# Sums of squares of q and k: from VectorE's reductions to ScalarE's squares, head by head

## The chip, the cores and the metric

The kernel runs on the 8 cores of one Trainium2 chip. Each core takes one sequence of the batch and computes it alone; the cores do not talk to each other. A core has the engines PE (matrix products), DVE (VectorE), ACT (ScalarE), POOL (GpSimd) and SP, which here only issues transfers. The engines run side by side, each through its own instructions in order, and wait for each other by semaphores. The metric is the device time of the slowest core in microseconds.

## The reference, cut to what matters

The network is a state-space layer, a feed-forward part with local attention (two layers deep), a linear-attention layer and a last part with experts. The change concerns the local attention:

```python
q, k, v = jnp.split(h @ wqkv, 3, axis=-1)           # 8 heads of 64 each
def l2norm(t):
    return t / jnp.clip(jnp.linalg.norm(t, axis=-1, keepdims=True), 1e-12)
...
q = l2norm(q) * qs
k = l2norm(k) * ksc
q, k = rotary_xpos(q, k)                             # products with cos and sin tables
o = local_attention(q, k, v)                         # windows of 128, softmax
x = x + o @ wo
```

Per row and head the kernel needs the sum of the squares of 64 numbers of q, and the same of k.

## The kernel before, in words

**Two stages.** `stage_one` computes the state-space layer and the attention with its feed-forward part, interleaved; `stage_two` the rest. Only stage one is touched; it takes about the first 290 us. A core has 512 rows, in 4 tiles of 128; with 2 layers that makes 8 attention tiles, the list `ATT`. They are numbered here from 0 to 7.

**One tile.** For each engine the program writes out by hand what it does in a tile, and no scheduler changes it. In tile g the engines do the attention of that tile, prepare q, k and v of the tile after it (`ahead`), and run the feed-forward hidden layer of the tile two before (`behind`, from tile 2 on). In between lie the scans of the state-space layer: four half rows a tile, at points A to D.

- PE: scores, the q product of the next tile, transposes of the probabilities of pairs 0 and 1, the v product, transposes of pairs 2 and 3, the k product, the hidden layer, transposes of the widened sums, probabilities times values, the down product, the transposes of the next q and k, and the output product.
- ACT (`attention` in the scalar block): eight exponentials with accumulated sums (`exps`), `square` of the next q, copies of the transposed probabilities (`take` 0 and 1), the copy of v, two decays, `take` 2, an inverse deviation, `square` of the next k, `take` 3, the widened sums, two decays, the gelus with a table load on either side, the inverse norms (which read the sums of squares), then copies of the turned sums, q and k.
- DVE (`attention` in the vector block): the four maxima, two scans, then `rotate` of q, the state products, statistics, two scans, `rotate` of k, `least_squares` (a clamp of the sums from below), two scans, the gate products (`hidden`), and so on.
- POOL: `scale_qk` adds the two halves of the rotation and multiplies them by the inverse norms; around it the rows of the state-space layer.

**Rotation.** `rotate` makes three DVE instructions: the sine product from the PSUM bank into `qk`, the sum of the squares over each head from `sq` into `ssq`, and the cosine product from the bank into `sq`, where the squares stood. The squares come from ACT, one instruction of 512 columns for q and one for k. In the trace `sq` is called one_scratch and `ssq` one_ssq. ACT's square must be complete before the sine product starts (semaphore `sq_ready`).

**Banks.** The attention's products share four PSUM banks in rotation (`block_products`). PE claims a bank by waiting until its product of four places before is emptied. The transposes of pair 2 so wait for the bank of q, which DVE's cosine product empties; the bank of the product of probabilities and values waits for the first gate products.

Of the kernel before, what the change touches and what calls it, by code (L numbers as in the profile page):

```python
# [22 lines left out]
ACT = mybir.ActivationFunctionType  # L23
ALU = mybir.AluOpType
AX = mybir.AxisListType.X
# [4 lines left out]
NT = L // P  # L30
# [7 lines left out]
DEPTH, NH, DH, WIN = 2, 8, 64, 128  # L38
# [172 lines left out]
ATT = [(l, t) for l in range(DEPTH) for t in range(NT)]  # L211
# [24 lines left out]
def block_products():  # L236

    def hidden(l, t):
        return [(("h", l, t, b), "dve") for b in range(HIDDEN_BANKS)]

    out = [(("hT", 0, t), "act") for t in range(NT)]
    out += [(("q", 0, 0), "dve"), (("k", 0, 0), "dve"), (("v", 0, 0), "act"), (("BCR",), "act")]
    out += [(("qT", 0, 0), "act"), (("kT", 0, 0), "act")]
    for g, (l, t) in enumerate(ATT):
        ahead = ATT[g + 1] if g + 1 < TILES else None
        out += [(("hT",) + ahead, "act")] if ahead and ahead[0] else []
        out += [(("s", l, t, p), "act") for p in range(PAIRS)]
        out += [(("q",) + ahead, "dve")] if ahead else []
        out += [(("pT", l, t, p), "act") for p in range(2)]
        out += [(("v",) + ahead, "act")] if ahead else []  # L250
        out += [(("pT", l, t, p), "act") for p in range(2, PAIRS)]
        out += [(("k",) + ahead, "dve")] if ahead else []
        out += hidden(*behind(g)) if behind(g) else []
        out += [(("rb", l, t), "act"), (("oT", l, t), "dve")]
        out += [(("down",) + behind(g), "dve")] if behind(g) else []
        out += [(("qT",) + ahead, "act"), (("kT",) + ahead, "act")] if ahead else []
        out += [(("nT",) + ATT[g - 1], "act")] if g else []
        out += [(("wo", l, t), "dve")]
    out += hidden(1, 2) + [(("down", 1, 2), "dve"), (("nT", 1, 3), "act")] + hidden(1, 3) + [(("out", 1), "dve"), (("down", 1, 3), "dve")]
    return out  # L260
# [10 lines left out]
def stage_one(nc, ctx, block, ps, mem, w, consts):  # L271
    def sb(name, shape, dt=F32):
        return mem.new("one_" + name, shape, dt)

    def sem(name):
        return ctx.enter_context(nc.semaphore("one_" + name))
# [13 lines left out]
    cols, at = {}, 0  # L290
    for name, n in (("norm_w", HC), ("norm_b", HC), ("in_b", 2 * IC), ("conv_b", IC), ("dt_b", IC),
# [19 lines left out]
    qk = sb("qk", [P, 2, FI])  # L311
# [13 lines left out]
    sq = sb("scratch", [P, 2, L])  # L325
# [5 lines left out]
    ssq = sb("ssq", [P, 2, NH])  # L331
# [33 lines left out]
    FB = Banks(block_products(), [ps[:, i, :] for i in range(FFN_BANKS)], sem("blk_filled"),  # L365
               {"act": sem("blk_act_emptied"), "dve": sem("blk_dve_emptied")})
# [17 lines left out]
    sq_ready = sem("sq_ready")  # L384
# [1 line left out]
    rnorm_ready = sem("rnorm_ready")  # L386
    qk_ready = sem("qk_ready")
    rotated = sem("rotated")
    sums_ready = sem("sums_ready")
    smax_ready = sem("smax_ready")  # L390
    rinv_ready = sem("rinv_ready")
    rwide_ready = sem("rwide_ready")
# [35 lines left out]
    for l in range(DEPTH):  # L428
# [10 lines left out]
        for part in range(2):  # L439
            at, b1 = (2 * l + part) * UC, w["L0_ffn_b1"][l, part * HID:(part + 1) * HID]  # L440
# [354 lines left out]
    def _(act):  # L795
        def run(out, src, func, **kw):
            tables.hold(func)
            return nc.scalar.activation(out, src, func, **kw)  # L798
# [101 lines left out]
        def square(l, t, i):  # L900
            g = l * NT + t
            bank = FB.filled(act, ("qk"[i], l, t))
            if g:
                act.wait_ge(rotated, g)
            run(sq[:, i, :], bank, ACT.Square).then_inc(sq_ready, 1)

        def values(l, t):
            free(run(vv[:, (l * NT + t) % 3, :], FB.filled(act, ("v", l, t)), ACT.Copy), FB)
# [5 lines left out]
        def attention(l, t):  # L914
# [24 lines left out]
            if ahead:  # L939
                square(*ahead, 0)  # L940
# [10 lines left out]
            if ahead:  # L951
                square(*ahead, 1)
# [78 lines left out]
        inverse_root(rstd[:], var[:], opening["var"], 2, rstd_ready)  # L1031
        ssm_inputs()
        square(0, 0, 0)
        square(0, 0, 1)
        values(0, 0)
# [23 lines left out]
    def _(dve):  # L1059
# [3 lines left out]
        def tt(out, a, b, op):  # L1063
            return nc.vector.tensor_tensor(out, a, b, op)  # L1064
# [110 lines left out]
        def rotate_sin(l, t, i):  # L1175

            g = l * NT + t
            name = "qk"[i]
            bank = FB.filled(dve, (name, l, t))
            dve.wait_ge(sq_ready, 2 * g + i + 1)  # L1180
            if g:
                FB.filled(dve, (name + "T",) + ATT[g - 1])
            if t == 0:
                dve.wait_ge(rope_ready, l + 1)
            swapped = bank.rearrange("p (h s d) -> p h s d", h=NH, s=2)[:, :, ::-1, :]
            sin = split3(rope[:, l, 2 * i + 1, t, :], 2).unsqueeze(1).to_broadcast([P, NH, 2, DH // 2])
            tt(qk[:, i, :].rearrange("p (h s d) -> p h s d", h=NH, s=2), swapped, sin, ALU.mult)

        def rotate_cos(l, t, i):

            heads = FB.bank(("qk"[i], l, t)).rearrange("p (h d) -> p h d", h=NH)
            cos = rope[:, l, 2 * i, t, :].unsqueeze(1).to_broadcast([P, NH, DH])
            dve.wait_ge(sums_ready, 2 * (l * NT + t) + i + 1)
            tt(sq[:, i, :].rearrange("p (h d) -> p h d", h=NH), heads, cos, ALU.mult).then_inc(FB.emptied_sem["dve"], 1)

        def rotate(l, t, i):
            rotate_sin(l, t, i)
            square_sums(l, t, i)
            rotate_cos(l, t, i)

        def square_sums(l, t, i):
            dve.wait_ge(sq_ready, 2 * (l * NT + t) + i + 1)
            nc.vector.reduce_sum(ssq[:, i, :], sq[:, i, :].rearrange("p (h d) -> p h d", h=NH), AX)\  # L1203
                .then_inc(sums_ready, 1)

        def least_squares(l, t):
            dve.wait_ge(sums_ready, 2 * (l * NT + t) + 2)
            nc.vector.tensor_scalar(ssq[:], ssq[:], 1e-24, None, ALU.max).then_inc(ssq_ready, 1)

        def attention(l, t):  # L1210
# [12 lines left out]
            if ahead:  # L1223
                rotate(*ahead, 0)
# [6 lines left out]
            if ahead:  # L1231
                rotate(*ahead, 1)
                least_squares(*ahead)
# [93 lines left out]
        for i in range(2):  # L1327
            rotate(0, 0, i)
        least_squares(0, 0)
        loads_done(dve, "window")  # L1330
        nc.vector.tensor_copy(window[:], window_table).then_inc(masks_ready, 1)
# [853 lines left out]
def program(nc, aps, result):  # L2185


    with ExitStack() as ctx:
        mem = Memory(nc)
        ps = ctx.enter_context(nc.psum_tensor("ps", [P, 8, 512], F32))  # L2190
        block = ctx.enter_context(nc.Block())
        first, later = stage_one(nc, ctx, block, ps, mem, aps, aps["shape_constants"])
        stage_two(nc, ctx, block, ps, first, later, result)
# [28 lines left out]
```

## Time and profile before

| | before |
|---|---|
| median of 3 runs | 461.83 us (460.32 to 463.55) |
| profiled execution, time | 462.05 us |
| profiled execution, span of the slowest core | 460.3 us (the cores lie between 452.7 and 460.3) |
| busy over the span: PE, DVE, ACT, POOL | 410.3, 302.6, 259.9, 243.6 us |
| chain that ended last, by engine | PE 70%, DVE 13%, ACT 8%, issue 3%, DMA 3%, POOL 2% |

The busy time of an engine is the time in which it executed; its share of the span is an average over stages with different limits. The chain goes back from the last instruction, at each step to what released it, so it names the work that the end waited for. PE, DVE, ACT and POOL are as above; PEld is the loading of weights into PE, and SPq the issuing of transfers by SP.

### The profile page before, as it was taken

To read this page: it belongs to the slowest core of one execution; us is meant where nothing else is said; L and a number is where in the kernel's file an instruction comes from. 1 tells how busy PE (TensorE), PEld (TensorE's weight loads), DVE (VectorE), ACT (ScalarE), POOL (GpSimd) and SP (SyncE) were. 2 spreads that over 40 slices of the span, in tenths; PEclk is the share of its full clock that TensorE was granted. 3 is DMA by queue.
4 is the path that set the end of the run, shared out by engine and by line. 5 is a ranking of instruction groups with operands and counts; after the bars stand their busy time and mean duration, and the time that the engine had idled before them with its cause. 6 is when DMAs were issued, how large, how long until landed. Compare 5 with 4: busy or idle time off the path is not lost.

```text
span 460.3 us, 6553 instructions; the slowest of 8 cores (452.7 to 460.3 us)
## 1 busy us (share of the span) xinstructions
PE 410.3 (89%) x2334; PEld 274.3 (60%) x2334; DVE 302.6 (66%) x509; ACT 259.9 (56%) x592; POOL 243.6 (53%) x140
## 2 busy tenths in 40 slices
PE   0699978689999889999986879998999999999997
PEld 0344435457768576767765767445455445877785
DVE  4392578989899999989958896720678105533321
ACT  1368755758687777868656766333387442343122
POOL 0194038497798999699788964226312004312420
PEclk9999898989999999999997979999999999999999
DMA  6878712001013101004148253000000000000000
GB/s 144 217 204 190 211 57 61 27 22 37 9 38 140 36 23 36 25 30 65 8 123 280 75 187 93 1 0 1 0 1 1 0 0 1 0 1 13 13 1 23
DMA packets 29350, 27.53 MB, mean 60 GB/s; under 512 B 14359, under 2 KB 24166, under 8 KB 29318
## 3 DMA queue, kind: packets, MB, share of 16 engines
q1 hardware_dynamic: 29318, 27.11, 21.8%
q8 instruction: 19, 0.31, 0.3%
q14 instruction: 13, 0.11, 0.1%
HBM read 25.50 MB, written 0.56 MB: 57 GB/s over the span
## 4 chain that ended last, share of the span: by engine, by line
PE 70%; DVE 13%; ACT 8%; issue 3%; DMA 3%; POOL 2%; SPq 1%; DVEq 0%; ACTq 0%; POOLq 0%
PE ps L1691 35%; PE ps L545 30%; DVE one_st L1140 3%; PE ps L554 2%; DMA one_xs<-one_xf 2%; PE ps L664 1%; DMA one_xs<-in_L_attn_x 1%; DVE one_scratch L1064 1%; DVE one_ssq L1203 1%; DVE one_qk L1064 1%; ACT L181 1%; PE ps L1699 1%; DVE one_hid L1299 1%; ACT one_dt L798 1%; DVE one_xs L1079 1%
## 5 line engine op out<-in xcount | busy, mean ns | idle before, releaser
L1388 POOL TENSOR_TENSOR one_st<-one_brow,one_xa 128x1024 f32<-128x1024 f32 x32 | 75.2, 2355 | 11.4 <-DMA one_brow<-rows_b 7.5
L1140 DVE TENSOR_TENSOR_SCAN one_st<-ps,one_st 128x512 f32<-128x512 f32 x64 | 74.5, 1206 | 1.8 <-POOL one_st L1388 1.8
L1403 POOL TENSOR_TENSOR one_y<-one_y,one_st 128x1024 f32<-128x1024 f32 x29 | 68.5, 2362 | 3.8 <-DVE one_st L1064 3.8
L545 PEld LDWEIGHTS ps<-one_hid,one_w 128*128 128x128 f32 (+1 forms) x384 | 46.0, 189 | 4.7 <-issue 2.2
L545 PE MATMUL ps<-one_hid,one_w 128*128 128x128 f32 (+1 forms) x384 | 47.9, 286 | 0.9 <-ACT one_hid L798 0.9
L545 PE MATMUL ps<-one_wqkv,one_hT 128*128 128x512 f32 x96 | 46.5, 610 | 2.4 <-ACT one_sm L798 2.4
L798 ACT ACTIVATE ps<-one_dt 128x512 f32<-128x512 f32 x64 | 36.4, 602 | 6.9 <-DVE one_st L1140 6.9
L1373 POOL TENSOR_TENSOR one_qk<-one_qk,one_scratch 128x1024 f32<-128x1024 f32 x8 | 18.9, 2360 | 34.0 <-DVE one_scratch L1064 34.0
L181 ACT ACT_TABLE_LOAD x26 | 33.4, 1283 | 5.8 <-PE ps L1691 3.9
L798 ACT ACTIVATE one_sm<-ps,one_nmax 128x256 f32<-128x256 f32 (+1 forms) x64 | 27.7, 457 | 14.0 <-DVE one_nmax L1216 14.0
L1064 DVE TENSOR_TENSOR one_st<-one_st,ps 128x1024 f32<-128x1024 f32 x29 | 35.1, 1211 | 0.2
L2134 POOL TENSOR_TENSOR two_vt<-two_v,two_decay_k 128x1024 f32<-128x1024 f32 x3 | 6.6, 2206 | 47.1 <-PE ps L1691 29.8
L2134 POOL TENSOR_TENSOR two_ogg<-two_og,two_gate 128x512 f32<-128x512 f32 x8 | 10.1, 1273 | 39.5 <-DVE two_og L1978 39.5
L1216 DVE TENSOR_REDUCE one_nmax<-ps 128x2 f32<-128x512 f32 (+1 forms) x32 | 18.4, 619 | 15.3 <-PE ps L545 15.1
L545 PEld LDWEIGHTS ps<-one_wqkv,one_hT 128*128 128x128 f32 x96 | 17.5, 195 | 17.4 <-issue 13.5
L545 PE MATMUL ps<-one_w,one_hid 128*128 128x256 f32 (+2 forms) x96 | 25.0, 403 | 2.0 <-DVE one_hid L1299 2.0
L545 PEld LDWEIGHTS ps<-one_w,one_hid 128*128 128x128 f32 (+2 forms) x96 | 17.4, 195 | 8.0 <-issue 3.7
L664 PEld LDWEIGHTS ps<-one_ident,one_sm 128*128 128x128 f32 x112 | 12.5, 141 | 15.1 <-DVE one_scratch L1064 9.5
L1378 POOL TENSOR_TENSOR one_qk<-one_qk,one_rnorm 128x1024 f32<-128x1024 f32 x8 | 15.3, 1909 | 10.5 <-ACT one_rnorm L798 10.2
L545 PE MATMUL ps<-one_wo,one_oT 128*128 128x256 f32 x64 | 18.3, 438 | 2.1 <-ACT one_kT L798 1.7
L545 PE MATMUL ps<-one_hid,one_vv 128*64 128x128 f32 x224 | 15.7, 297 | 4.9 <-DVE one_hid L1299 4.9
L664 PE MATMUL ps<-one_ident,one_sm 128*128 128x128 f32 x112 | 15.7, 277 | 4.6 <-DVE one_scratch L1064 3.7
(220 smaller groups left out, 873.7 us busy)
## 6 DMA issues: line engine op xcount, KB each, us to landing
one_brow<-rows_b SPq DMA_DIRECT2D x16, 256.0 KB, 3.6
one_wqkv<-in_L_ffn_wqkv SPq DMA_DIRECT2D x2, 1536.0 KB, 9.7
one_w<-in_L_ffn_w SPq DMA_DIRECT2D x2, 1364.0 KB
one_w<-in_L_ffn_w SPq DMA_DIRECT2D x2, 640.0 KB
one_in_w<-in_L_attn_in_w SPq DMA_DIRECT2D x1, 1024.0 KB, 7.9
one_wo<-in_L_ffn_wo SPq DMA_DIRECT2D x2, 512.0 KB, 9.6
two_wq<-in_L_attn_Wq SPq DMA_DIRECT2D x1, 1024.0 KB, 7.0
two_w1t<-in_W_turned SPq DMA_DIRECT2D x1, 1024.0 KB, 15.7
```

The source lines that it names most:

```text
L181: self.nc.scalar.preload_act_table_set(self.now)
L545: return pe.matmul(out, lhsT, rhs, start=first, stop=last)
L664: last = pe.transpose(bank[:, h, k, :], sm[:, p, h, k * P:(k + 1) * P], ident)
L798: return nc.scalar.activation(out, src, func, **kw)
L1064: return nc.vector.tensor_tensor(out, a, b, op)
L1140: nc.vector.tensor_tensor_scan(s, decay[:, i % 2, :], s, 0.0, ALU.mult, ALU.add).then_inc(scanned, 1)
L1216: nc.vector.tensor_reduce(nmax[:, p, :], bank[:, :, lo:], AX, ALU.max, negate=True)\
L1373: nc.gpsimd.tensor_tensor(qk[:], qk[:], sq[:], ALU.add).then_inc(rotated, 1)
L1388: nc.gpsimd.tensor_tensor(st[:, slot:slot + 2, :], row, xa[:, 2 * half:2 * half + 2, :], ALU.mult)\
L1403: nc.gpsimd.tensor_tensor(rows, rows, st[:, slot:slot + 2, :], ALU.add).then_inc(y_added, 1)
L1691: return pe.matmul(out, lhsT, rhs, start=first, stop=last)
L2134: return nc.gpsimd.tensor_tensor(out, a, b, op)
```

## The change

ACT now squares q and k head by head: eight instructions of 64 columns for each of the two, in place of one of 512, and each leaves the sum of its squares in one column of `ssq`. DVE's reduction is gone, and with it its semaphore `sums_ready`; the clamp waits for ACT's `sq_ready` instead, and the cosine product follows the sine product at once. ACT gets a wait more ahead of the squares, for the turned q or k of the tile before. The sine product still waits for the squares.

```diff
         def square(l, t, i):
             ...
             if g:
                 act.wait_ge(rotated, g)
-            run(sq[:, i, :], bank, ACT.Square).then_inc(sq_ready, 1)
+                FB.filled(act, ("qk"[i] + "T",) + ATT[g - 1])
+            for h in range(NH):
+                at = slice(h * DH, (h + 1) * DH)
+                last = run(sq[:, i, at], bank[:, at], ACT.Square, accum_out=ssq[:, i, h:h + 1])
+            last.then_inc(sq_ready, 1)
...
             cos = rope[:, l, 2 * i, t, :].unsqueeze(1).to_broadcast([P, NH, DH])
-            dve.wait_ge(sums_ready, 2 * (l * NT + t) + i + 1)
             tt(sq[:, i, :].rearrange("p (h d) -> p h d", h=NH), heads, cos, ALU.mult).then_inc(FB.emptied_sem["dve"], 1)
 
         def rotate(l, t, i):
             rotate_sin(l, t, i)
-            square_sums(l, t, i)
             rotate_cos(l, t, i)
 
-        def square_sums(l, t, i):
-            dve.wait_ge(sq_ready, 2 * (l * NT + t) + i + 1)
-            nc.vector.reduce_sum(ssq[:, i, :], sq[:, i, :].rearrange("p (h d) -> p h d", h=NH), AX)\
-                .then_inc(sums_ready, 1)
-
         def least_squares(l, t):
-            dve.wait_ge(sums_ready, 2 * (l * NT + t) + 2)
+            dve.wait_ge(sq_ready, 2 * (l * NT + t) + 2)
```

On ACT, tile 3 before, from the exponentials (into one_sm) over the square of q, the copies of probabilities (one_hid), v (one_vv), decays (into ps), and the square of k to the widened sums (one_turned) and the next decays:

```order
L798 ACTIVATE one_sm,one_rsum<-ps,one_nmax 128x256 x8
L798 ACTIVATE one_scratch<-ps 128x512
L798 ACTIVATE one_hid<-ps 128x2x256 x2
L798 ACTIVATE one_vv<-ps 128x512
L798 ACTIVATE ps<-one_dt 128x512 x2
L798 ACTIVATE one_hid<-ps 128x2x256
L798 ACTIVATE one_rstd<-one_var 128x1
L798 ACTIVATE one_rstd<-one_rstd 128x1
L798 ACTIVATE one_scratch<-ps 128x512
L798 ACTIVATE one_hid<-ps 128x2x256
L798 ACTIVATE one_turned<-one_rsum 128x256 x2
L798 ACTIVATE ps<-one_dt 128x512 x2
```

The same place of the changed kernel, on the same engine:

```order
L797 ACTIVATE one_sm,one_rsum<-ps,one_nmax 128x256 x8
L797 ACTIVATE one_scratch,one_ssq<-ps 128x64 x8
L797 ACTIVATE one_hid<-ps 128x2x256 x2
L797 ACTIVATE one_vv<-ps 128x512
L797 ACTIVATE ps<-one_dt 128x512 x2
L797 ACTIVATE one_hid<-ps 128x2x256
L797 ACTIVATE one_rstd<-one_var 128x1
L797 ACTIVATE one_rstd<-one_rstd 128x1
L797 ACTIVATE one_scratch,one_ssq<-ps 128x64 x8
L797 ACTIVATE one_hid<-ps 128x2x256
L797 ACTIVATE one_turned<-one_rsum 128x256 x2
L797 ACTIVATE ps<-one_dt 128x512 x2
```

Nothing changes its place; the two squares have become eight instructions each, which write one_ssq as well.

On DVE, tile 3 before, from the rotation of q (sine product into one_qk, sum, cosine product into one_scratch) to that of k and the clamp:

```order
L1064 TENSOR_TENSOR one_qk<-ps,one_rope 128x512
L1203 TENSOR_REDUCE one_ssq<-one_scratch 128x8
L1064 TENSOR_TENSOR one_scratch<-ps,one_rope 128x512
L1064 TENSOR_TENSOR one_st<-one_st,ps 128x1024
L1070 BN_STATS one_stat<-one_xs 128x6
L1073 BN_AGGR one_mv<-one_stat 128x2
L1075 TENSOR_SCALAR one_var<-one_mv 128x1
L1140 SCALAR_TENSOR_TENSOR one_st<-ps,one_st 128x512 x2
L1064 TENSOR_TENSOR one_qk<-ps,one_rope 128x512
L1203 TENSOR_REDUCE one_ssq<-one_scratch 128x8
L1064 TENSOR_TENSOR one_scratch<-ps,one_rope 128x512
L1208 TENSOR_SCALAR one_ssq<-one_ssq 128x16
```

The same place of the changed kernel:

```order
L1067 TENSOR_TENSOR one_qk<-ps,one_rope 128x512
L1067 TENSOR_TENSOR one_scratch<-ps,one_rope 128x512
L1067 TENSOR_TENSOR one_st<-one_st,ps 128x1024
L1073 BN_STATS one_stat<-one_xs 128x6
L1076 BN_AGGR one_mv<-one_stat 128x2
L1078 TENSOR_SCALAR one_var<-one_mv 128x1
L1143 SCALAR_TENSOR_TENSOR one_st<-ps,one_st 128x512 x2
L1067 TENSOR_TENSOR one_qk<-ps,one_rope 128x512
L1067 TENSOR_TENSOR one_scratch<-ps,one_rope 128x512
L1204 TENSOR_SCALAR one_ssq<-one_ssq 128x16
```

The two reductions are gone and the rest keeps its order.

## Rows read from the trace of the kernel before

**Rows 1.** Busy time by stage, tile 5: stretch, length, engines, granted clock, DMA share

```profile
175.90:201.70 25.80, 24.98 (x184) 18.66 (x183) 24.10 (x38) 19.93 (x52) 21.73 (x10) 1.00 0.09 27
```

**Rows 2.** Chain that ended last, q half of tile 5: start, us, what

```profile
183.48 0.60 DVE one_ssq L1203
184.10 0.70 DVE one_scratch L1064
```

**Rows 3.** Timeline, ACT, tile 5: start, us, engine, line, operation [idle before <-releaser]

```profile
178.39 0.47 ACT L798 ACTIVATE one_sm<-ps,one_nmax 128x256 f32<-128x256 f32 x1 [1.36 <-DVE one_nmax L1216]
...
181.55 0.51 ACT L798 ACTIVATE one_sm<-ps,one_nmax 128x256 f32<-128x256 f32 x1
...
182.00 0.64 ACT L798 ACTIVATE one_scratch<-ps 128x512 f32<-128x512 f32 x1
...
182.48 1.13 ACT L798 ACTIVATE one_hid<-ps 128x512 f32<-128x512 f32 x2
...
184.36 0.60 ACT L798 ACTIVATE one_vv<-ps 128x512 f32<-128x512 f32 x1 [0.75 <-PE ps L545]
```

**Rows 4.** Timeline, DVE and PE, tile 5: sine product of q, transposes of pairs 2, 3

```profile
182.84 0.64 DVE L1064 TENSOR_TENSOR one_qk<-ps,one_rope 128x512 f32<-128x512 f32 x1
...
184.85 1.09 PE L664 MATMUL ps<-one_ident,one_sm 128*128 128x128 f32 x8 [0.53 <-DVE one_scratch L1064]
```

**Rows 5.** Timeline, ACT: first and last exponential of tile 4; an accumulated square, stage two

```profile
152.50 0.37 ACT L798 ACTIVATE one_sm<-ps,one_nmax 128x128 f32<-128x128 f32 x1 [1.20 <-DVE one_nmax L1216]
...
154.91 0.40 ACT L798 ACTIVATE one_sm<-ps,one_nmax 128x128 f32<-128x128 f32 x1
...
257.88 0.42 ACT L798 ACTIVATE two_uT<-two_vbasis 128x256 f32<-128x256 f32 x1
...
258.30 0.21 ACT L798 ACTIVATE two_rate<-two_rate 128x24 f32<-128x24 f32 x1
```

**Rows 6.** One line's instructions: VectorE's sums, ns min/median/max, first and last start

```profile
L1203 DVE TENSOR_REDUCE one_ssq<-one_scratch x16: 668/676/677, 34.4 to 215.3; 128x8 f32<-128x512 f32 x16
```

**Rows 7.** Timeline, k half of tile 5: ACT, DVE, PE and POOL

```profile
187.69 0.60 ACT L798 ACTIVATE one_scratch<-ps 128x512 f32<-128x512 f32 x1 [0.56 <-PE ps L545]
...
188.84 0.67 DVE L1064 TENSOR_TENSOR one_qk<-ps,one_rope 128x512 f32<-128x512 f32 x1
...
190.82 2.33 DVE L1140 TENSOR_TENSOR_SCAN one_st<-ps,one_st 128x512 f32<-128x512 f32 x2
...
191.71 1.14 ACT L798 ACTIVATE one_in_w<-ps,one_col 128x128 f32<-128x128 f32 x4
...
193.06 1.61 DVE L1299 SCALAR_TENSOR_TENSOR one_hid<-ps,one_col,one_in_w 128x128 f32<-128x128 f32 x6
...
193.81 1.73 PEld L545 LDWEIGHTS ps<-one_hid,one_vv 128*64 128x64 f32 x32 [0.17 <-DVE one_hid L1299]
...
195.69 1.90 POOL L1378 TENSOR_TENSOR one_qk<-one_qk,one_rnorm 128x1024 f32<-128x1024 f32 x1 [2.44 <-ACT one_rnorm L798]
...
198.69 1.09 PE L554 MATMUL ps<-one_ident,one_qk 128*128 128x128 f32 x8
```

**Rows 8.** Timeline, opening and tiles 0 and 1: ACT and PE

```profile
29.50 0.60 ACT L798 ACTIVATE one_scratch<-ps 128x512 f32<-128x512 f32 x1 [0.36 <-PE ps L545]
...
32.93 0.60 ACT L798 ACTIVATE one_vv<-ps 128x512 f32<-128x512 f32 x1 [1.12 <-PE ps L545]
...
60.92 3.59 PE L545 MATMUL ps<-one_dt,one_mean_w 128*16 128x512 f32 x8 [1.14 <-DVE one_dt L1115]
...
93.98 1.24 PE L554 MATMUL ps<-one_ident,one_qk 128*128 128x128 f32 x8 [3.23 <-POOL one_qk L1378]
```

**Rows 9.** Timeline, DVE, tile 4: the clamp of the sums

```profile
164.09 1.25 DVE L1208 TENSOR_SCALAR one_ssq<-one_ssq 128x16 f32<-128x16 f32 x1
```

**Rows 10.** Busy time by stage: 4 us of tile 1 after PE's wait

```profile
94.00:98.00 4.00, 4.00 (x16) 3.47 (x17) 3.25 (x3) 2.97 (x6) 4.00 (x2) 0.60 0.00 0
```

**Rows 11.** Timeline, DVE, tile 7: statistics, waiting for shifted rows

```profile
240.25 0.43 DVE L1070 BATCH_NORM_STATS2 one_stat<-one_xs 128x6 f32<-128x256 f32 x1 [4.59 <-DMA one_xs<-one_xf]
```

## What the change will do to the time: a prediction

> **What bounds the kernel now.** The profiled execution took 462.05 us, 460.3 of them span; the median of the three timed runs is 461.83, so I make the sum against 462.05. All 16 squares and their sums lie in the first half, the last sum at 215.3 [rows 6], so I read that half tile by tile. The busy time by stage of tile 5, one of four alike, has 24.98 us of PE and 24.10 of DVE in 25.80 us, but only 19.93 of ACT and 21.73 of POOL [rows 1]. Two engines are nearly full, and ACT looks like the one with room. But a share is an average, so next I read the chain of waits, to see which DVE work PE is held by. At the q half of tile 5 it runs through VectorE's sum (0.60), then the cosine product (0.70) [rows 2], and from there into PE's transposes of the second half of the probabilities [rows 4]. So the sum that the change takes out does stand on the path. Last I read ACT's own order: after the eighth exponential, at 182.00, comes the square of q, and 0.48 us later the copies that PE and DVE need [rows 3]. The square is done just before DVE's sine product starts at 182.84, and PE then waits 0.53 us for the cosine product [rows 4]. DVE is hardly held by the square today: that near tie is what the change disturbs.
>
> **What is removed.** 16 sums of 676 ns on DVE [rows 6]. Only the start of the next row counts: 183.48 to 184.10, about 0.6 us each on the path [rows 2]; together 10 us of DVE time, of which at most the seven q halves and part of the k halves could come off the end.
>
> **What is added.** Each square of 512 columns becomes eight of 64 columns, and each brings an accumulator read, as the exponentials show (two rows for each call in the trace). No row has this form, so I bound the price of a pair. Eight pairs of 256 columns start every 0.451 us (178.39 to 181.55, seven steps) [rows 3]; eight of 128 columns every 0.344 us (152.50 to 154.91) [rows 5]. That is 0.107 us per 128 columns, so a pair of 64 columns comes to 0.29. Those have a bias column as operand, which the squares have not. The one accumulated square without it, 256 columns in stage two, goes from 257.88 to the next row at 258.30, that is 0.42 [rows 5]; 192 columns fewer leave 0.26. I take 0.27, so eight take 2.16 us where one takes 0.48: **1.68 us more of ACT for each square**. The far ends: if a read hid completely, a pair would cost the spacing of plain copies, near 0.13 (0.48 less 448 columns at 0.84 ns, the slope above), and 0.56 us would be added; if the narrower form saved nothing against 128 columns, a pair would cost 0.344, and 2.27 us would be added.
>
> The Trainium skill (ScalarE: Activation LUTs, section What ACT_TABLE_LOAD costs) gives an ACTIVATE without pointer operands 186 ns plus 0.833 ns a column, of which 93 ns overlap with the next; for 64 columns that is 146 ns, an estimate that puts no price on the read. By it eight would take 1.17 us, 0.69 more than now. The 0.42 us at 256 columns [rows 5] is 0.11 above its 0.31, so the read does not look free.
>
> The added wait of ACT for the turned q of the tile before costs nothing: the scores that ACT has just taken the exponentials of were made from those turned rows.
>
> **The q half (tiles 2, 3, 5, 6).** Squares start at 182.00 and end at 184.16. DVE's sine product, which still waits for them, starts at 184.2 instead of 182.84: 1.36 late. Without the sum the cosine product follows it directly, so it ends 0.7 late (1.36 less 0.6 and a little). PE's transposes, already waiting for just this row [rows 4], start 0.7 late. The copies behind the squares on ACT are 1.68 late, but ACT waits 0.75 for the v product afterwards [rows 3], so ACT comes back to about 0.9 late and is again held by PE at the k product, where it waits 0.56 [rows 7].
>
> **The k half.** The square of k starts 0.7 late with PE. Everything behind it on ACT until the next wait is 0.7 + 1.68 = 2.4 late: the last copy of probabilities, the widened sums, two decays, the table load, the gelus. The first two gelus end at 191.71 + 0.57 = 192.28 now, and DVE takes them up at 193.06 [rows 7], so 0.78 of the 2.4 is covered and DVE's gate products start 1.6 late. DVE by its own work is no later: its scans start at 190.82 now [rows 7] and would start 1.5 late, held by the decays. PE's product of probabilities and values claims the bank that the first gate product empties and already waits 0.17 for it [rows 7]. So **a tile is 1.6 us longer**. Behind that, POOL's scaling of q and k, which waits 2.44 for the inverse norms [rows 7], is about 2.1 late, ending near 199.7; PE comes to it at 198.69 + 1.6 = 200.3, so it stays covered. Four such tiles: **6.4 us**.
>
> **The other places.** Opening: two squares from 29.50 end at 33.8, and the v copy behind them leaves at 32.93 now [rows 8]; SiLU and what follows shift by **0.9**. Tile 0: the step rates stand behind the square of q on ACT, and PE's mean waits 1.14 for DVE's clip of them [rows 8]: **1.7**, which also covers the later k half. Tile 1 (no gelus): PE waits 3.23 for POOL's scaled q and k [rows 8], which starts with the cosine product of k; that is 0.7 + 1.68 late, less the 0.6 sum and some 0.55 by which the square is ahead of DVE in the k half (187.69 + 0.60 against 188.84 in tile 5 [rows 7]): **1.15**. Tile 4: VectorE's clamp takes 1.25 us for its 16 columns [rows 9], so DVE stands there for something that is not ACT, and lateness ahead of it can vanish in it. Between 0 and 0.9 I take **0.4**. Given back: in tile 7 DVE waits 4.59 for rows that queue behind weight loads [rows 11]; these loads keep most of their distance to the start of tile 6, so a longer tile 6 shortens this wait: **-1.1**.
>
> Sum: 0.9 + 1.7 + 1.15 + 6.4 + 0.4 - 1.1 = 9.45, so 462.05 + 9.45 = **471.5 us**. A pair at 0.26 gives 470.5, at 0.29 474; at 0.344 the squares cost 2.27, each of the four tiles 2.8 and the sum is 16, or 478.
>
> **The rivals.**
> *Reads that hide.* If the accumulator read costs no time, 0.56 us is added per square: less than the 0.86 that waiting and the sum are worth at the q half, and less than the 0.78 covered at the k half. The loop gains about 0.3 in four tiles, tile 0 loses 0.6: 461.5 us. Against it: 0.42 and 0.45 for 256 columns, where a copy would need 0.27. The skill's price above, without a read, leads here too.
> *VectorE's relief decides (faster).* Place: the q half, PE's wait for the cosine product. If the eight squares end before DVE arrives at 182.84, the 0.6 us sum comes straight off seven tiles: 462.05 - 4.2 = 457.9. That needs eight within 0.84 us, 0.105 a pair, and it breaks even near 0.17. For it: the sum is on the chain [rows 2]. Against: no pair in the trace starts closer than 0.34.
> *The clock falls.* PE gets two gaps in a tile, about 1.2 and 1.0 us. After the 3.23 us wait of tile 1 the granted clock was 0.60 for 4 us [rows 10], between its two levels, 1.2 and 2.4 GHz. If the new gaps did the same, some 1.4 us a tile would be lost in four tiles: 477. Against: tile 5 holds its clock at 1.00 through the waits it has now [rows 1].
>
> **How the numbers follow.** Forecast 75%, between 466.5 and 478 with the unsure pair price and what the covers hide; clock 13% at 477; hidden reads 7% at 461.5; relief 5% at 457.9. The range 466.5 to 478 leaves out hidden reads, relief and a little of the first two. About 1% (4.6 us) is what a measurement here can tell from no change. Faster is the relief, 0.05; same is hidden reads and the low edge of the forecast, 0.09; slower the rest, 0.86.
>
> **What would show it.** Right: the sums gone, DVE about 10 us less busy; 128 squares of 64 columns and 128 reads on ACT, a pair every 0.27, 16 times 1.68 or some 27 us more of its time; DVE's sine products waiting for ACT's scratch; PE's wait at the second transposes up from 0.53 to about 1.2, and one of about 1 at the product with the values; tiles 2, 3, 5 and 6 near 27.4 us; PE's clock unchanged; the wait of tile 7 shorter. Wrong: pairs at 0.2 or less, or tiles no longer although ACT is late, which would mean that PE's banks or DVE had more slack than the rows show.

## The result, and the profile after

The changed kernel takes **467.37 us** (median of 4 runs, 466.26 to 467.87) against 461.66 (4 runs, 460.32 to 463.55) for the kernel before: a ratio (of the means) of **1.0117**, interval 1.0089 to 1.0146. The profiled execution took 466.26 us, 464.5 of them span. In some executions the cores of one die ran at a lower granted clock; the comparisons leave these out, and two of the runs below have no ratio for that reason.

The page of the changed kernel: the busy times, the first entries of the chain of waits, and three groups (busy us, mean ns | idle time before them and what ended most of it).

```profile
PE 412.2 (89%) x2334; PEld 274.9 (59%) x2334; DVE 293.9 (63%) x493; ACT 276.7 (60%) x832; POOL 244.0 (53%) x140
...
PE 64%; ACT 16%; DVE 8%; issue 5%; DMA 5%; POOL 1%; SPq 0%; DVEq 0%; ACTq 0%; POOLq 0%
...
L797 ACT ACTIVATE one_scratch<-ps 128x64 f32<-128x64 f32 x128 | 26.7, 259 | 4.2 <-PE ps L544 4.0
...
L797 ACT ACTIVATION_READ_ACCUMULATOR one_scratch<-ps 128x1 f32 x128 | 26.3, 245 | 0.0
...
L663 PE MATMUL ps<-one_ident,one_sm 128*128 128x128 f32 x112 | 15.7, 277 | 7.3 <-DVE one_scratch L1067 6.3
```

DVE has 8.7 us less work and ACT 16.8 more. DVE's share of the chain fell from 13% to 8%, and ACT's rose from 8% to 16%: the waiting moved from one helper of PE to the other. PE's own busy time is nearly the same (1.9 us more); the rest of what it lost, it lost in waits. Rows of the kernel before are from its slowest core, 3, and those of the changed kernel from its slowest, 0, unless another is named. Tile 5 by stage, the answer to [rows 1]:

```profile
178.63:205.26 26.63, 25.09 (x184) 18.72 (x182) 23.09 (x36) 21.83 (x82) 22.84 (x11) 1.00 0.12 26
```

It is 0.83 us longer, PE is busy as before, and the clock stays at 1.00 (2.4 GHz). The timeline of its q half, against [rows 3] and [rows 4] (start, us, engine, line, operation, idle time and releaser):

```profile
184.67 0.26 ACT L797 ACTIVATE one_scratch<-ps 128x64 f32<-128x64 f32 x1
184.78 0.25 ACT L797 ACTIVATION_READ_ACCUMULATOR one_scratch<-ps 128x1 f32 x1
...
184.87 0.27 ACT L797 ACTIVATE one_scratch<-ps 128x64 f32<-128x64 f32 x1
...
186.05 0.32 ACT L797 ACTIVATE one_scratch<-ps 128x64 f32<-128x64 f32 x1
...
186.24 1.19 ACT L797 ACTIVATE one_hid<-ps 128x512 f32<-128x512 f32 x2
186.54 0.69 DVE L1067 TENSOR_TENSOR one_qk<-ps,one_rope 128x512 f32<-128x512 f32 x1 [0.94 <-issue]
...
187.15 0.68 DVE L1067 TENSOR_TENSOR one_scratch<-ps,one_rope 128x512 f32<-128x512 f32 x1
...
187.89 1.09 PE L663 MATMUL ps<-one_ident,one_sm 128*128 128x128 f32 x8 [0.89 <-DVE one_scratch L1067]
```

Read the starts, not the durations, which overlap: pairs begin **0.196 us** apart (184.67 to 186.24 is eight), so the squares hold ACT for 1.57 us instead of 0.48: **1.09 more**. In the k half it is the same (190.73 to 192.32 below, 1.59, against 0.50 before). DVE's sine product follows 0.30 after ACT's next row has begun, and PE's wait goes from 0.53 to 0.89. The k half, against [rows 7]:

```profile
190.73 0.22 ACT L797 ACTIVATE one_scratch<-ps 128x64 f32<-128x64 f32 x1 [0.56 <-PE ps L544]
...
192.32 0.65 ACT L797 ACTIVATE one_hid<-ps 128x512 f32<-128x512 f32 x1
192.57 0.69 DVE L1067 TENSOR_TENSOR one_qk<-ps,one_rope 128x512 f32<-128x512 f32 x1 [0.60 <-PE ps L544]
...
195.90 1.62 ACT L797 ACTIVATE one_in_w<-ps,one_col 128x128 f32<-128x128 f32 x6
...
196.62 1.64 DVE L1295 SCALAR_TENSOR_TENSOR one_hid<-ps,one_col,one_in_w 128x128 f32<-128x128 f32 x6
197.29 1.73 PEld L544 LDWEIGHTS ps<-one_hid,one_vv 128*64 128x64 f32 x32 [0.60 <-DVE one_hid L1295]
```

The wait of the weight load for the first gate product goes from 0.17 to 0.60. These two waits, +0.36 and +0.43, are the whole 0.8 us of a tile.

Each tile's length can be read as the time from PE's first window product of a tile to that of the next. The medians of the eight cores, in us:

| tile | 0 | 1 | 2 | 3 | 4 | 5 | 6 |
|---|---|---|---|---|---|---|---|
| before | 25.54 | 24.10 | 25.85 | 26.22 | 25.35 | 25.85 | 25.66 |
| after | 27.46 | 24.70 | 27.37 | 26.65 | 25.27 | 26.65 | 26.46 |
| difference | +1.92 | +0.60 | +1.52 | +0.43 | -0.08 | +0.80 | +0.80 |

Together +6.0. Tile 0 begins at 46.67 instead of 46.95 (the cores differ among themselves by more), and from tile 7's start to the end it is some 0.8 us shorter.

### The profile page after: what moved, and what is told of

Its sections match the earlier page's. It is cut to its first block, busy times and chain, and to the rows that moved or that the text cites. A ratio compares the mean times of both kernels' runs of the same rounds, so it can differ in the third digit from the quotient of the medians.

```text
span 464.5 us, 6777 instructions; the slowest of 8 cores (459.8 to 464.5 us)
## 1 busy us (share of the span) xinstructions
PE 412.2 (89%) x2334; PEld 274.9 (59%) x2334; DVE 293.9 (63%) x493; ACT 276.7 (60%) x832; POOL 244.0 (53%) x140
## 4 chain that ended last, share of the span: by engine, by line
PE 64%; ACT 16%; DVE 8%; issue 5%; DMA 5%; POOL 1%; SPq 0%; DVEq 0%; ACTq 0%; POOLq 0%
PE ps L1687 34%; PE ps L544 25%; ACT one_scratch L797 4%; ACT one_sm L797 4%; PE ps L553 2%; ACT L181 2%; DMA one_xs<-one_xf 2%; PE ps L663 1%; DVE one_st L1143 1%; DVE one_scratch L1067 1%; DMA one_brow<-rows_b 1%; PE ps L1695 1%; DMA one_xs<-in_L_attn_x 1%; DVE one_hid L1295 1%; ACT one_dt L797 1%
## 5 line engine op out<-in xcount | busy, mean ns | idle before, releaser
L797 ACT ACTIVATE one_scratch<-ps 128x64 f32<-128x64 f32 x128 | 26.7, 259 | 4.2 <-PE ps L544 4.0
L544 PE MATMUL ps<-one_w,one_hid 128*128 128x256 f32 (+2 forms) x96 | 26.3, 419 | 2.0 <-DVE one_hid L1295 2.0
L797 ACT ACTIVATION_READ_ACCUMULATOR one_scratch<-ps 128x1 f32 x128 | 26.3, 245 | 0.0
```

The source lines that it names most:

```text
L544: return pe.matmul(out, lhsT, rhs, start=first, stop=last)
```

## The experiments

**The two halves apart.** DVE keeps its sum, and ACT its one square, in one of the two halves.

```diff
-            for h in range(NH):
-                ... accum_out=ssq[:, i, h:h + 1])
+            if i == 0:          # i == 1 in the second kernel
+                for h in range(NH):
+                    ... accum_out=ssq[:, i, h:h + 1])
+            else:
+                last = run(sq[:, i, :], bank, ACT.Square)
...
```

> ScalarE sums the squares of q only; VectorE sums those of k as before. Theory (eight pairs cost ACT 1.57 us, 1.09 more than one square, and only what the covers leave counts): in tiles 2, 3, 5, 6 the cosine product of q ends about 0.36 late and the rest follows, so each is 0.36 longer; tile 0 is about 1.1 longer, tile 1 about 0.4. Together about +3 us, ratio near 1.006. Rival one (a port collision and the clock in tiles 1 and 2 make up most of the 5.7 us): all or nothing, tiles 3, 5, 6 unchanged, tiles 1 and 2 together either as before or 2 us longer. Rival two (the k half alone costs): ratio 1.000.

> ScalarE sums the squares of k only; VectorE sums those of q as before. Theory: the gelus start 1.09 late, 0.78 of it is covered, so tiles 2, 3, 5, 6 are 0.3 longer each; tile 0 about 0.5 (1.09 less the 0.6 of the sum), tile 1 near 0. Together about +1.7 us, ratio near 1.0035. Rival one (collision and clock in tiles 1 and 2): tiles 3, 5, 6 unchanged. Rival two (the q half alone costs): ratio 1.000, or a little faster for the sum taken off.

Measured: q alone 1.0036 (1.0010 to 1.0062), tile 5 at 26.21; k alone 1.0050 (1.0019 to 1.0081), tile 5 at 26.29. In each the wait of PE in the half that was changed grows as it does in the changed kernel, and the other stays. Tile 5 with q alone, then with k alone (core 0 of each):

```profile
185.06 1.09 PE L664 MATMUL ps<-one_ident,one_sm 128*128 128x128 f32 x8 [0.90 <-DVE one_scratch L1071]
...
194.03 1.73 PEld L545 LDWEIGHTS ps<-one_hid,one_vv 128*64 128x64 f32 x32 [0.17 <-DVE one_hid L1308]
```

```profile
186.71 1.10 PE L664 MATMUL ps<-one_ident,one_sm 128*128 128x128 f32 x8 [0.53 <-DVE one_scratch L1071]
...
196.12 1.73 PEld L545 LDWEIGHTS ps<-one_hid,one_vv 128*64 128x64 f32 x32 [0.61 <-DVE one_hid L1308]
```

The halves cost 0.36 and 0.44 in tile 5, and 0.80 together: neither pays, and they do not interact there. The rivals fall. Two other tiles missed what was expected. In tile 3 q alone costs nothing and k alone 0.24, since DVE's clamp stands in the way (0.64 us before, 0.28 with q alone on core 3; next experiment). In tile 4, which neither expectation names, q alone costs 0.43 and k alone 0.50, while both together take 0.08 off; the account of tile 4 below says why.

**No sums at all.** ACT's single square stays, DVE's reductions are gone, and the sums of squares are a constant.

```diff
-            for h in range(NH):
-                ... accum_out=ssq[:, i, h:h + 1])
+            run(sq[:, i, :], bank, ACT.Square).then_inc(sq_ready, 1)
...
+        dve.memset(ssq[:], 1.0)
```

> No sums of squares at all: one square of 512 columns as before, VectorE's reduction left out, the sums are a constant. This is the most that VectorE's relief can be worth. Theory: the 0.6 us sum is on the path in the q half of seven tiles, where PE waited 0.53 for the cosine product, so 3.5 to 4.5 us faster, ratio near 0.991. Rival (the sums were hidden behind PE after all): ratio 1.000, then the removal was worth nothing and the 5.7 us are the whole price of the squares.

Measured: 0.9886 (0.9833 to 0.9940). Tiles 2 and 5 lose 0.73 and 0.72 us, and PE's wait at the second transposes is gone. So VectorE's sums did stand on the path, and about 1.1% (0.6 to 1.7) is what taking them away for nothing gives. Tiles 3 and 6 lose nothing (26.21 against 26.22, and 25.67 against 25.66), although their PE has lost the same wait. The reason stands in DVE's clamp of 16 columns behind the k half. The rows of tile 3 before, after, and without sums (POOL's row first; core 3 of the first two, core 1 of the third):

```profile
137.43 2.37 POOL L1388 TENSOR_TENSOR one_st<-one_brow,one_xa 128x1024 f32<-128x1024 f32 x1
...
139.18 0.64 DVE L1208 TENSOR_SCALAR one_ssq<-one_ssq 128x16 f32<-128x16 f32 x1
```

```profile
138.14 2.37 POOL L1384 TENSOR_TENSOR one_st<-one_brow,one_xa 128x1024 f32<-128x1024 f32 x1
...
139.99 0.55 DVE L1204 TENSOR_SCALAR one_ssq<-one_ssq 128x16 f32<-128x16 f32 x1
```

```profile
131.93 2.36 POOL L1382 TENSOR_TENSOR one_st<-one_brow,one_xa 128x1024 f32<-128x1024 f32 x1
132.22 2.09 DVE L1201 TENSOR_SCALAR one_ssq<-one_ssq 128x16 f32<-128x16 f32 x1
```

The clamp takes 0.16 or 0.17 us in tile 2 before. Here it ends within 0.03 us of POOL's row each time (139.80 and 139.82, 140.51 and 140.54, 134.29 and 134.31), whatever time it began. The Trainium skill (SBUF — State Buffer, section Who interferes with whom) says that a VectorE tensor_scalar in a two-port mode and GpSimd exclude each other for a whole instruction, and the one that issues second waits; the ends of these rows agree, though none shows the mode. A DVE that comes earlier only stands there longer, and PE waits for it at the gate products instead (1.02 us without sums, 0.29 before, on core 3). In tile 6 without sums the clamp takes 1.76 us, and there too it ends with POOL's row.

**Squares without reads.** The eight squares stay, without their accumulators, and no sum is computed.

```diff
-                last = run(sq[:, i, at], bank[:, at], ACT.Square, accum_out=ssq[:, i, h:h + 1])
+                last = run(sq[:, i, at], bank[:, at], ACT.Square)
...
+        dve.memset(ssq[:], 1.0)
```

> The changed kernel, whose eight squares of 64 columns per half are kept but without the accumulated sum, so without the eight accumulator reads; the sums are nowhere computed (their tile is filled with ones once). Theory (the read is what a pair costs over a plain copy; a start every 0.196 us becomes one every 0.14 or so, eight take 1.15, 0.65 us more than one square of 512, which is below the 0.7 that the q half and the 0.63 that the k half can take without cost): tiles 2, 3, 5 and 6 go back to about 25.6 to 25.9 us, and the kernel to 460.5 to 463, a ratio of 0.998 to 1.003. Rival (the number of instructions sets the price and the read only fills a gap between them): starts stay 0.196 apart and the time stays near 467, a ratio of 1.012.

Measured: 0.9988 (0.9964 to 1.0013), on a chip where the granted clock was 0.81 through tiles 2 and 3 (the kernel before took 474.3 to 476.9 us there). The q half of tile 5 on core 0, and that tile by stage on core 1, where it lies wholly at clock 1.00:

```profile
193.17 1.06 ACT L797 ACTIVATE one_scratch<-ps 128x64 f32<-128x64 f32 x8
...
194.00 1.20 ACT L797 ACTIVATE one_hid<-ps 128x512 f32<-128x512 f32 x2
...
194.31 0.69 DVE L1067 TENSOR_TENSOR one_qk<-ps,one_rope 128x512 f32<-128x512 f32 x1 [0.16 <-issue]
```

```profile
189.20:214.70 25.50, 25.04 (x185) 18.72 (x183) 23.38 (x36) 20.11 (x65) 22.27 (x10) 1.00 0.10 28
```

Eight squares take 0.83 us, 0.104 each (0.14 was expected), so the read is worth 0.09 of the 0.196: the reads cost 16 x 8 x 0.09 = 12 us of ACT, and the narrow squares alone another 6. Without the reads, and without DVE's sum, tile 5 is 25.5, 0.35 shorter than before and just under the 25.6 to 25.9 expected. The rival, that the number of instructions sets the price, falls.

**Both sums.** ACT's accumulated sums, and DVE's reductions at their old place as well, into a tile that nobody reads.

```diff
             rotate_sin(l, t, i)
+            nc.vector.reduce_sum(ssq2[:, i, :], ...).then_inc(sums_ready, 1)
             rotate_cos(l, t, i)
```

> The changed kernel, and beside ScalarE's accumulated sums also VectorE's 16 reductions as before, into a spare tile that nobody reads, at their old place between the sine and the cosine product. Theory (each reduction of 0.68 us stands on the path of its half, so taking them out did give something back, and the longer squares took more): both costs add up, the q half is some 0.6 us and the k half up to 0.6 us later than in the changed kernel; tile 5 comes to 27.5 to 28, and the kernel to 472 to 476, a ratio of 1.021 to 1.029. Rival (with the longer squares, VectorE waits anyway and the reductions lie in that wait, so that taking them out gave nothing): the time of the changed kernel, a ratio of 1.012.

> ScalarE's accumulated sums and VectorE's reductions into a spare tile together, once more: where it ran first, TensorE's granted clock was 0.81 in tiles 2 and 3, and it was 1.0172 of the kernel before with tile 5 at 27.55. Theory (each reduction stands on the path): where the clock holds 1.00, tiles 2, 3, 5 and 6 are all about 0.9 us longer than in the changed kernel, and the ratio is 1.020 to 1.027. Rival (tile 5 alone is affected): 1.015 to 1.018.

Measured: 1.0172 (1.0128 to 1.0216) on the chip with clock 0.81 in tiles 2 and 3, less than the 1.021 to 1.029 expected. The second run has no ratio; on the six cores whose tiles 3 and 5 lie at clock 1.00, tiles 2, 3 and 5 take 27.5 to 27.8 us, against 26.65 for tiles 3 and 5 after the change, as the theory has it. Tile 5 of the first run:

```profile
202.18 0.68 DVE L1203 TENSOR_REDUCE one_ssq<-one_scratch 128x8 f32<-128x512 f32 x1
...
203.64 1.09 PE L665 MATMUL ps<-one_ident,one_sm 128*128 128x128 f32 x8 [1.62 <-DVE one_scratch L1069]
```

PE's wait is 0.73 longer than after the change, and the tile 0.9. The reductions are on the path; the change did give that back, and it took more. Against the kernel before, whose wait is 0.53, the wait grows by 1.09, all of ACT's added time: with the sum kept, the q half has no room.

**Squares of q earlier.** With q alone on ACT, its squares go ahead of the last exponential, and DVE rotates q ahead of the reciprocal of the exponentials' sums.

```diff
                 for h in range(2):
+                    if ahead and (p, h) == (PAIRS - 1, 1):
+                        square(*ahead, 0)
                     last = run(sm[:, p, h, lo:2 * P], ..., ACT.Exp, ...)
...
-            if ahead:
-                square(*ahead, 0)
...
+            if ahead:
+                rotate(*ahead, 0)
             FB.emptied(dve, ("s", l, t, PAIRS - 1))
             nc.vector.reciprocal(rsum[:], rsum[:]).then_inc(rinv_ready, 1)
-            if ahead:
-                rotate(*ahead, 0)
```

> The kernel with only the sums of q on ScalarE (k's square and reduction as before the change), and the eight squares of q moved ahead of the last of the eight exponentials on ScalarE; VectorE takes the reciprocal of the exponentials' sums behind the rotation of q instead of ahead of it. Theory (what costs is that VectorE's sine product waits for the end of the squares): they end about 0.45 us earlier, which takes the 0.36 off tiles 2, 3, 5 and 6 that the q half alone had cost; tile 5 at or just under 25.85, tile 0 stays longer by 1.2 to 1.5; the kernel at 461.5 to 463, a ratio of 0.998 to 1.001. Rival (the copies behind the squares on ScalarE are what is late, and they are as late as without the move): nothing changes against q alone, a ratio of 1.0036, tile 5 at 26.2.

> The squares of q ahead of the last exponential, once more, as its first run has no comparison. There tile 5 took 26.7 us, 0.5 more than with q alone on ScalarE, and PE's k product waited 1.33 us for the last exponential, which then came behind the squares. Theory (the exponentials' end frees a bank that PE claims for the k product, so the squares only moved their delay from VectorE to PE): tile 5 at 26.7 again, tiles 2 and 3 at 26.7 too where the clock holds 1.00, a ratio of 1.005 to 1.009. Rival (the first run was disturbed): tile 5 at 25.8 to 26.2, a ratio of 0.999 to 1.0036.

Measured: no ratio in the first run (tile 5 at 26.68); in the second 1.0084 (1.0062 to 1.0106), tile 5 at 26.66. That is 0.45 worse than without the move. Tile 5 of the second run:

```profile
183.31 0.56 ACT L798 ACTIVATE one_sm<-ps,one_nmax 128x256 f32<-128x256 f32 x1
183.59 0.69 DVE L1071 TENSOR_TENSOR one_qk<-ps,one_rope 128x512 f32<-128x512 f32 x1 [0.59 <-issue]
...
184.10 1.96 PE L545 MATMUL ps<-one_wqkv,one_hT 128*128 128x512 f32 x4 [1.33 <-ACT one_sm L798]
```

DVE's sine product still follows ACT's next row by 0.28, but that row is now the last exponential, some 1.6 us later than it stood, and PE's v product (the expectation calls it the k product) waits 1.33 for it. Both theories of the first expectation fall; that of the second holds.

**Three heads of k.** In the kernel before, ACT sums three heads of k and squares the other five at once; DVE sums five.

```diff
...
+                for h in range(3):
+                    at = slice(h * DH, (h + 1) * DH)
+                    run(sq[:, i, at], bank[:, at], ACT.Square, accum_out=ssq[:, i, h:h + 1])
+                run(sq[:, i, 3 * DH:], bank[:, 3 * DH:], ACT.Square).then_inc(sq_ready, 1)
...
+            own = 3 * i
+            nc.vector.reduce_sum(ssq[:, i, own:], ...)
```

> The kernel before the change, in which three heads of k alone are squared with an accumulated sum on ScalarE and the other five in one square of 320 columns; VectorE's reduction of k has 320 columns instead of 512, that of q is as before. Theory (a pair takes 0.196 us, and the k half has some 0.63 us of room on ScalarE): ScalarE takes 3 x 0.196 + 0.32 = 0.91 us instead of 0.48, 0.43 more, inside the room; VectorE's reduction is 0.2 us shorter, of which PE can get back its wait of 0.17 for the first gate product; tile 5 at 25.65 to 25.75, the kernel 0.4 to 1 us faster, a ratio of 0.997 to 1.000. Rival (k's sums cost what ScalarE takes, with no room): tile 5 at 26.1, a ratio of 1.002 to 1.004.

Measured: 0.9993 (0.9973 to 1.0013), tile 5 at 25.84. ACT takes 0.93 us (185.78 to 186.71) and DVE's sum 0.2 less, as worked out; but the time does not move, and the 0.1 to 0.2 us that a tile should have gained do not come. The weight load for the first gate product:

```profile
191.90 1.73 PEld L545 LDWEIGHTS ps<-one_hid,one_vv 128*64 128x64 f32 x32 [0.17 <-issue]
```

The same 0.17, now put down to issue, though DVE's gate products begin 0.16 earlier in the tile: it was never DVE's, so there was nothing to gain in the k half. The rival (a loss) falls too: 0.45 us more of ACT is covered. No kernel tried beats the one before by more than its interval, but for the one without sums.

**Normalization first.** In tile 1 of the changed kernel DVE's normalization row (L1082) fell into POOL's scaling of q and k and took 1.99 us instead of 0.39. Moved ahead of the scans there, it starts before POOL does.

```diff
+            if g == 1:
+                norm_ends(*ATT[0])
             scans((l, t, "C"))
...
-            if g:
+            if g > 1:
                 norm_ends(*ATT[g - 1])
```

> The changed kernel, but in tile 1 VectorE normalizes the rows (one tensor_scalar) before the two scans of point C and not after them, so that it does not fall into POOL's scaling of q and k. If that collision (2.0 us where the same row took 0.39 before) costs time, tile 1 with tile 2 is about 1.5 us shorter than in the changed kernel and the ratio to before near 1.0085. If the delay is covered by PE's wait for POOL anyway, it stays at 1.0117.

```profile
88.97 0.41 DVE L1082 TENSOR_SCALAR one_xs<-one_xs,one_mv,one_rstd 128x256 f32<-128x256 f32 x1
```

Measured: 1.0103 (1.0039 to 1.0167), an interval that holds both forecasts, 1.0085 and 1.0117. The tiles say more: tiles 1 and 2 together take 51.5 us against 51.8 (medians of the eight cores, which differ by up to 3 us), not 1.5 less. The stall is gone, and PE's wait for POOL's scaled rows in tile 1 stays (2.27 us, 2.08 with the stall, on core 0). So most of the stall was covered.

**The changed kernel once more.**

> The changed kernel once more, beside the two others on one chip: a ratio of 1.0117 again, 1.009 to 1.015, tile 5 at 26.65, if nothing hangs on the chip that ran it first; where TensorE's granted clock is lower in tiles 2 and 3, PE is the bound there and the ratio is smaller, 1.005 to 1.009.

Measured: 1.0125 (1.0101 to 1.0149), tile 5 at 26.66.

Not tried: letting DVE's sine product start before the squares are done. ACT and DVE would then read one bank at once, and what that does is left open.

## Why the prediction was right, and where its terms were not

The forecast was slower, 471.5 us between 466.5 and 478.0; 467.37 lies inside, near its lower edge. Sign and mechanism held: ACT's longer squares hold DVE's sine product and the gelus, and PE waits twice a tile. The size was off by about half, and that the time still lies in the range is luck: two errors of opposite sign, the price of a pair and the room at the two halves, nearly cancelled. One sign that I had named for being wrong did come, "pairs at 0.2 or less". With the measured price my own working gives nothing in the opening, 1.1 in tile 0, 0.05 in tile 1 and 0.42 in each of the four like tiles, some 2.8 us before tiles 4 and 7: about 465 us, below the range. Other signs came at a smaller size: ACT got 16.8 us more and not 27, and PE's wait in tile 5 is 0.89 and not 1.2.

**The term that failed is the price of a pair: 0.27, where 0.196 was measured.** The step was "The one accumulated square without it ... 0.42", from which I took 192 columns off [rows 5]. That was one row of another stage (the second of two such rows), read from its start to the next. Its accumulator read stands between:

```profile
258.21 0.19 ACT L798 ACTIVATION_READ_ACCUMULATOR two_uT<-two_vbasis 128x1 f32 x1
```

The next row starts 0.09 us after this read (258.30), as behind the squares' reads (184.78 to 184.87), so it waited for nothing more. The excess lies in the square itself: 0.33 us from its start to its read, where the 0.11 of a 64-column square (184.67 to 184.78) and 192 columns at 0.84 ns make 0.27. It reads two_vbasis and not a PSUM bank; whether that is the reason is not shown. The two exponential rows gave 0.29 for 64 columns with a bias column, and I had no price for that column. The difference from the measured pair, 0.29 - 0.196, is 0.094. The Trainium skill (ScalarE: Activation LUTs, section What ACT_TABLE_LOAD costs) gives about 93 ns for each pointer operand, and this difference agrees. The estimate of 146 ns for 64 columns without a pointer, worked out from the same section of the Trainium skill, does not hold here: 104 were measured. Each square thus costs 1.09 us more instead of 1.68.

**The halves of a tile.** By the forecast's own working, 1.09 in place of 1.68 would give +0.11 in the q half and +0.31 in the k half. Measured are 0.36 and 0.44: the second error. I let DVE start 0.04 after the last square; it starts 0.30 after ACT's next row begins. And of the 0.78 that I called cover in the k half, the 0.15 from the end of the second gelu (195.90 + 0.57) to DVE's row at 196.62 is no slack. The 0.17 that I read as PE waiting for DVE there was not DVE's (three heads of k). As the runs show it, the q half has room for some 0.7 us of added ACT time once DVE's sum of 0.68 is gone, and none with it (both sums); the k half has room for 0.63.

**The other places.**
- Opening, 0.9 forecast: nothing. PE's wait for ACT there is 0.76 in both kernels (34.94 before, on core 0; 34.86 after), so the later v copy was covered.
- Tile 0, 1.7 forecast, 1.92 measured, although the pairs were cheaper. The waits for q at the transposes and at the mean grow by 0.43 and 0.71, all of the 1.09 and a little more; but I had the k half in that, and it adds 0.43 of its own: PE's wait for POOL goes from 2.06 to 2.49, and stays 2.06 with q alone.

```profile
59.76 3.59 PE L544 MATMUL ps<-one_dt,one_mean_w 128*16 128x512 f32 x8 [1.85 <-DVE one_dt L1118]
...
67.46 1.21 PE L553 MATMUL ps<-one_ident,one_qk 128*128 128x128 f32 x8 [2.49 <-POOL one_qk L1374]
```

- Tiles 1 and 2, 2.75 forecast (the terms named for tile 1 make 1.23 and not 1.15), 2.12 measured together; how it divides differs from core to core, and so does the clock behind PE's wait in tile 1 (0.63 from 94.6 to 98.6 on core 0).
- Tiles 3, 5 and 6, 1.6 each forecast: 0.43, 0.80 and 0.80. Tile 3 was not like the others, since the clamp beside POOL's row held it before; I worked out one tile and took four alike.
- Tile 4, 0.4 forecast: -0.08, but not because the clamp took the lateness in, as I had allowed for. On core 3 the clamp starts at the same place of the tile as before (13.5 us from its start) and ends 0.61 later in it, with POOL's row, which is itself later; PE begins its product with the values 0.60 later. What made up for it is another row. Before, DVE's normalization (L1079) fell into POOL's scaling and took 1.62 us, and PE then waited 0.44 for DVE at the output product:

```profile
168.60 1.90 POOL L1378 TENSOR_TENSOR one_qk<-one_qk,one_rnorm 128x1024 f32<-128x1024 f32 x1 [0.99 <-ACT one_rnorm L798]
169.04 1.62 DVE L1079 TENSOR_SCALAR one_xs<-one_xs,one_mv,one_rstd 128x256 f32<-128x256 f32 x1
...
173.90 1.99 PE L545 MATMUL ps<-one_wo,one_oT 128*128 128x256 f32 x8 [0.44 <-DVE one_xf L1064]
```

After the change it takes 0.39, POOL's scaling is the longer of the two, and PE's wait is gone (core 3):

```profile
164.97 1.87 DVE L1204 TENSOR_SCALAR one_ssq<-one_ssq 128x16 f32<-128x16 f32 x1
...
170.43 2.27 POOL L1374 TENSOR_TENSOR one_qk<-one_qk,one_rnorm 128x1024 f32<-128x1024 f32 x1 [1.31 <-ACT one_rnorm L797]
170.54 0.39 DVE L1082 TENSOR_SCALAR one_xs<-one_xs,one_mv,one_rstd 128x256 f32<-128x256 f32 x1
```

This row takes 1.60 to 1.64 us on all eight cores before and 0.39 or 0.40 after. With one half alone it keeps 1.6 to 1.7, and there tile 4 does get longer, by 0.43 and 0.50. I had not looked at this row.

- Tile 7, 1.1 to be given back: some 0.8. That it comes from DVE's shorter wait for rows is not settled: the wait varies between 2 and 5 us over the cores, in both kernels.

**The rivals.** Reads that hide: no, they take 0.09 each. My price for that far end had a slip: 0.48 less 448 columns at 0.84 ns is 0.104 and not 0.13, just what the squares without reads take. VectorE's relief: real, but smaller than ACT's price; with free sums it is 1.1%. Its condition was "0.105 a pair", and squares without reads come to 0.104: there the tile does get shorter, by 0.35. The falling clock: not in tile 5, at 1.00 with the longer waits.

## What to carry over

When work moves from an engine on the path to one with room by its share, ask how much room it has at that place: here 0.63 us in the k half, and some 0.7 in the q half only once DVE's own work there was gone, while ACT was idle 44% of the span. An accumulated sum per head costs a whole short instruction and its read, so one reduction over eight heads on DVE (0.68 us) was cheaper than eight accumulators (1.09 us more). And take the price of a new form from the spacing of many like rows, and correct for the operands in which they differ, rather than from one row that fits.

## What was not expected of the hardware

Pairs of 64-column squares and their accumulator reads start 0.196 us apart, while the durations on the rows (0.26 and 0.25) add up to more than twice that; by start to start, the read is 0.09 us. A DVE row of 16 columns, 0.16 us by itself, lasted up to 2.09 us and ended with POOL's row in all three kernels shown.
